# Gate as z/2 (1 + tanh(z/2)) instead of silu(z) in the dense expert passes of a four-layer gated kernel

**Trace summary.** One profiled execution on the slowest core, in us unless ns is written; L12 is line 12 of the kernel. 1 busy time (PEld: TensorE's weight loads), 2 busy tenths in 40 slices (PEclk: granted clock), 3 DMA queues, 4 the chain that ended last, 5 costly groups with the idle time before them and its releaser, 6 DMA issues.

```text
span 996.5 us, 17173 instructions
## 1 busy us (share of the span) xinstructions
PE 849.1 (85%) x6369; PEld 527.2 (53%) x6369; DVE 669.8 (67%) x1410; ACT 531.7 (53%) x852; POOL 307.4 (31%) x253
## 2 busy tenths in 40 slices
PE   5867999867478787888879999888889899999997
PEld 3334556454346565564545555555445556565654
DVE  6986988789735787275364588758777657744444
ACT  5923345446346887055668643664446885433332
POOL 2002343312763556203045661102445335100000
PEclk9978999988789999796989999999999999999999
DMA  8951443202366875502014452112445445433332
GB/s 291 368 166 39 144 128 109 94 17 73 134 230 208 257 236 162 183 35 64 2 64 128 127 175 84 59 34 64 135 152 160 128 128 167 151 96 108 99 98 88
DMA packets 60367, 129.12 MB, mean 130 GB/s; under 512 B 9315, under 2 KB 25073, under 8 KB 60290
## 3 DMA queue, kind: packets, MB, share of 16 engines
q1 hardware_dynamic: 55682, 119.17, 38.7%
q0 software_dynamic: 4608, 8.94, 2.4%
HBM read 83.95 MB, written 48.27 MB: 133 GB/s over the span
## 4 chain that ended last, share of the span: by engine, by line
PE 45%; DVE 20%; issue 14%; ACT 11%; POOL 5%; DMA 4%; SPq 0%; POOLq 0%; ACTq 0%; DVEq 0%
PE ps L1477 18%; PE ps L1493 9%; DMA arena<-seats 3%; POOL seats L737 2%; PE ps L1856 2%; DVE x L2367 2%; PE ps L1564 2%; PE ps L1842 1%; PE ps L1776 1%; POOL arena L706 1%; ACT arena L1322 1%; DVE ctx_sb L2351 1%; DVE stats L2063 1%; PE ps L1421 1%; PE ps L1750 1%
## 5 line engine op out<-in xcount | busy, mean ns | idle before, releaser
L1477 PE MATMUL ps<-turned_buf,wb 128*128 128x512 f16 x576 | 134.3, 382 | 2.5 <-DVE ctx_sb L2351 2.0
L1477 PE MATMUL ps<-turned_buf,W 128*128 128x512 f16 x576 | 134.0, 383 | 2.5 <-POOL W L759 1.3
L2351 DVE SCALAR_TENSOR_TENSOR ctx_sb<-ps,ctx_sb 128x512 f32<-128x512 f32 x96 | 66.2, 689 | 100.7 <-PE ps L1477 73.0
L2358 DVE TENSOR_TENSOR ctxT<-ctx_sb,ctxT 128x512 f16<-128x512 f32 x96 | 73.0, 761 | 64.0 <-ACT ctxT L1033 63.5
L1033 ACT ACTIVATE ctxT<-ctx_sb 128x512 f16<-128x512 f32 x96 | 60.2, 627 | 96.2 <-DVE ctx_sb L2351 96.1
L756 POOL TENSOR_SCALAR W<-W 128x768 f32<-128x768 f32 x32 | 69.7, 2178 | 130.8 <-ACT wb L1045 67.0
L1025 ACT ACTIVATE ctx_sb<-ps 128x512 f32<-128x512 f32 x96 | 57.2, 596 | 95.9 <-PE ps L1477 95.7
L1421 PE MATMUL ps<-turned_buf,W 128*128 128x512 f16 x360 | 87.7, 397 | 3.4 <-issue 2.7
L1477 PEld LDWEIGHTS ps<-turned_buf,W 128*128 128x128 f16 x576 | 55.9, 99 | 64.0 <-issue 4.9
L1477 PEld LDWEIGHTS ps<-turned_buf,wb 128*128 128x128 f16 x576 | 55.7, 99 | 63.6 <-DVE ctx_sb L2351 3.4
L744 POOL DMA_INDIRECT slots<-arena x64 | 64.3, 1005 | 52.7 <-ACT arena L1096 39.5
(11 more groups left out here) (423 smaller groups left out, 1675.2 us busy)
## 6 DMA issues: line engine op xcount, KB each, us to landing
W<-in_w SPq DMA_DIRECT2D x75, 384.0 KB, 3.6
seats<-k_st SPq DMA_DIRECT2D x8, 1152.0 KB, 10.9
arena<-seats SPq DMA_DIRECT2D x32, 288.0 KB
kept<-W SPq DMA_DIRECT2D x24, 384.0 KB, 4.1
kept<-wb SPq DMA_DIRECT2D x24, 384.0 KB, 4.2
W<-kept SPq DMA_DIRECT2D x24, 384.0 KB, 3.0
wb<-kept SPq DMA_DIRECT2D x24, 384.0 KB
wb<-in_w SPq DMA_DIRECT2D x16, 384.0 KB, 3.6
```

The lines of the kernel that those rows point to most:

```text
L1477: last = nc.tensor.matmul(bank(4 + n), w4[k % 4][:, w, n * D + c * P:n * D + (c + 1) * P], x16[:, i, c, half * HALF:(half + 1) * HALF], st ...
L2351: nc.vector.scalar_tensor_tensor(h_g[:, g % 2, :], bank(5), 1.0 / WSCALE, h_s[:, g % 2, :], ALU.mult, ALU.mult).then_inc(sem("gated"), 1)
L2358: nc.vector.tensor_tensor(h_16[:, g % 2, 1, :], h_g[:, g % 2, :], h_16[:, g % 2, 0, :], ALU.subtract)\
```

**Old kernel.**

| what | value |
|---|---|
| time, median of 3 runs | 996.9 us (994.83 to 997.45) |
| the profiled execution: time; span | 998.29 us; 996.5 us |
| busy share of the span: TensorE, VectorE, ScalarE, GpSimd | 85%, 67%, 53%, 31% |
| table loads of ScalarE at the silu of the passes | 22, 1283 ns each |
| table loads at the Exp instructions between them (L1322, L1205, L1245, L1336) | 10, 8, 2, 2 |

**Reference program.**

```python
# third layer
mid = jax.nn.silu(gate) * up
out = jnp.einsum('ebtf,efd->ebtd', mid, Wd)
return jnp.einsum('bte,ebtd->btd', weights, out)
# fourth layer
for e in range(n_exp):
    g = jax.nn.silu(x @ gate_w[e].T)
    u = x @ up_w[e].T
    y = g * u @ down_w[e].T
    out = out + y * w[:, e:e + 1]
```

**Modification.** In all 96 steps ScalarE writes tanh(z/2) instead of silu(z) into h_s. VectorE gets one more instruction in each step, h_s = (h_s + 1) * bank 4, and its multiplication with the up sums takes the factor 0.5/WSCALE^2. The next step's gate matmuls wait for that added instruction (semaphore gate_read) instead of for ScalarE's.

```diff
+        def by_tanh(p, k):
+
+            return p < len(PASS) and k < NT[PASS[p][0]]
+
+        def gates_read(g):
+
+            return sum(by_tanh(p, k) for p in range(4) for k in range(NT[PASS[p][0]]) if PASS_AT[p] + k < g)
+
+        def last_by_tanh(g):
+
+            return any(by_tanh(p, k) for p in range(4) for k in range(NT[PASS[p][0]]) if PASS_AT[p] + k == g - 1)
...
-                nc.scalar.activation(h_s[:, g % 2, :], bank(4), ACT.Silu, scale=1.0 / WSCALE).then_inc(sem("silu_done"), 1)
+                form, factor = (ACT.Tanh, 0.5) if by_tanh(p, k) else (ACT.Silu, 1.0)
+                nc.scalar.activation(h_s[:, g % 2, :], bank(4), form, scale=factor / WSCALE).then_inc(sem("silu_done"), 1)
...
-                for n, read, done in ((0, "silu_done", "gate_mm"), (1, "gated", "gu_done")):
-                    if g:
-                        pe.wait_ge(sem(read), HALVES + g)
+                for n, done in ((0, "gate_mm"), (1, "gu_done")):
+                    if n == 0 and last_by_tanh(g):
+                        pe.wait_ge(sem("gate_read"), gates_read(g))
+                    elif g:
+                        pe.wait_ge(sem("gated" if n else "silu_done"), HALVES + g)
...
                 dve.wait_ge(sem("silu_done"), HALVES + g + 1)
+                if by_tanh(p, k):
+                    nc.vector.scalar_tensor_tensor(h_s[:, g % 2, :], h_s[:, g % 2, :], 1.0, bank(4), ALU.add, ALU.mult)\
+                        .then_inc(sem("gate_read"), 1)
+                    dve.wait_ge(sem("gate_read"), gates_read(g + 1))
                 dve.wait_ge(sem("gu_done"), HALVES + g + 1)
                 if g >= 2:
                     dve.wait_ge(sem("h_lo"), HALVES + g - 1)
-                nc.vector.scalar_tensor_tensor(h_g[:, g % 2, :], bank(5), 1.0 / WSCALE, h_s[:, g % 2, :],
-                                               ALU.mult, ALU.mult).then_inc(sem("gated"), 1)
+                nc.vector.scalar_tensor_tensor(h_g[:, g % 2, :], bank(5), 0.5 / WSCALE ** 2 if by_tanh(p, k) else 1.0 / WSCALE,
+                                               h_s[:, g % 2, :], ALU.mult, ALU.mult).then_inc(sem("gated"), 1)
```

**Outcome.** Slower: a run takes 0.76% more time than it did.

The changed kernel takes 1005.83 us (median of 12 runs), the kernel before 997.58 us in the same comparison: ratio 1.0076, 95% interval 1.0058 to 1.0095, so 0.8% slower. Forecast was 993.5 us with a range of 985 to 1003.

What follows compares the result with a forecast made beforehand. TensorE was taken to bound the lone passes; beside attention the limit changes among TensorE, VectorE and ScalarE. 997 us, minus 10 for removed table loads, plus 6.5 for the added VectorE instruction, gave 993.5 us, range 985 to 1003.

Steps and rivals of the forecast that it cites:

- Table loads go, because tanh and Exp share a table: At the passes' activations and attention's Exps: tanh and Exp need one load at the start, so the switching loads go.
- The count of 44: 22 loads at the silu line and 22 at the Exps go, 44 x 1.283 us = 56 us of ScalarE.
- The loads give back half of TensorE's idle time, 10 us: Overlap with attention, 497 to 562, 636 to 682, 765 to 840 us: half of 19.5 us idle returns, minus 10 us.
- The added instruction costs 6.5 us, since VectorE's own idle time takes up most: From 562 to 636 and 682 to 765 us: 30 steps add 21 us, VectorE's idle time absorbs most; plus 6.5 us.
- a forecast of 4: From 562 to 636 us, VectorE busy 61.8 of 74 us: the added instruction was estimated to cost 4 us.
- forecast were 2.5 us: From 682 to 765 us, VectorE busy 64.2 of 83 us: the added instruction was estimated to cost 2.5 us.
- The added instruction costs nothing where the passes run alone: Lone passes, about 38 steps: silu and the new instruction, 0.60 + 0.69 us, fit the 2.6 us before the next gate product.
- The way to a slower kernel that was named: In the two VectorE-heavy stretches, program order passes on 14 of 21 us, loads return 7: 1004 us; slower had chance 0.28.

**Why the prediction was wrong.**

The forecast was 997 us, minus 10 for removed table loads, plus 6.5 for the added VectorE instruction: 993.5 us, faster. Measured were 1005.83 us, slower by 0.8%. The main cause is the added VectorE instruction: with tanh but without that instruction the kernel takes 0.9930 of the time before, with it 1.0076, a difference of 14.6 us (give or take 3.5, an estimate from the intervals), and putting it into only the 28 steps of the two stretches where VectorE was fullest (steps 9 to 23 and 31 to 45, 562 to 629 and 688 to 767 us in the trace of before, called the full stretches below) costs 11.9 of them.

**Table loads go, because tanh and Exp share a table: right.** None is left at the passes. The count of 44 was one too high: 43 went, 55.2 us of ScalarE, as one load at an Exp stands ahead of the passes and stays. The Trainium skill, "ScalarE: Activation LUTs", section "Table sets: the hidden batching unit", lists tanh in the set whose anchor is exp; the trace agrees, with no load in 96 steps among the Exps. The section "What ACT_TABLE_LOAD costs" of that page puts a switch at about 2.66 us, drain included. Here the measurement decides for less: in the kernel before, a load of 1.28 us began at 513.06 us, 0.01 us after the instruction ahead of it ended, and the Exp behind it at 514.36, 1.30 us later.

**The loads give back half of TensorE's idle time, 10 us: right in kind, by the medians 3 us too large.** With tanh and without the added instruction the kernel won 7.0 us, with an interval of 4 to 10. Half of the idle time in each of three stretches was not how it came back: in the stretch of 767 to 822 us, where loads stood between attention's Exps and ScalarE was busy 46.6 of 55.2 us, TensorE's whole idle time of 4.5 us came back and a little more (5.2 us). From 497 to 562 us, with 9.0 us of idle time, 0.8 us came back (2.0 against a second trace of the old code). From 629 to 688 us nothing did (59.2 us before, 60.2 with tanh alone): in the step that was looked at, both loads of a pair ran while ScalarE had to wait for TensorE. The chain of waits from 636 to 682 us had named loads too (5.6% for those at L1322); the load that ended at 660.31 us was followed by an Exp whose matmuls had ended at 660.29, and a load in the chain is no gain where these two end together.

**The added instruction costs 6.5 us, since VectorE's own idle time takes up most: this is the step that failed.** It costs 14.6 us. The price of one instruction was right (0.69 us forecast, 0.683 measured), the stretches were the right ones, and the share that is passed on was mis-sized: 28 instructions of 0.683 us are 19.1 us, of which 11.9 came through (give or take 4), 62% and not 31%. By the traces the first full stretch was sized about right, 4.8 us for a forecast of 4. The second was not: forecast were 2.5 us, and with tanh in place it took 74.0 us without the added instruction and 82.9 with it, 8.9 us more. Idle time of an engine that works in program order can be used only at the place where it lies. The timeline of the changed kernel shows a step of the first full stretch with none at the place that counts:

```profile
604.24 0.60 ACT L1038 ACTIVATE ctx_sb<-ps 128x512 f32<-128x512 f32 x1 [0.25 <-PE ps L1492]
...
604.75 0.69 DVE L2377 TENSOR_TENSOR ctxT<-ctx_sb,ctxT 128x512 f16<-128x512 f32 x1
605.36 1.66 DVE L2386 SCALAR_TENSOR_TENSOR x<-ps,arena,x 128x256 f32<-128x256 f32 x4
...
606.38 1.52 PE L1508 MATMUL ps<-W,ctxT 128*128 128x256 f16 x12 [0.88 <-DVE x L2386]
...
608.12 0.25 DVE L2809 SCALAR_TENSOR_TENSOR arena<-arena,tg_ffn 128x32 f32<-128x32 f32 x1
608.40 0.69 DVE L2364 SCALAR_TENSOR_TENSOR ctx_sb<-ctx_sb,ps 128x512 f32<-128x512 f32 x1
609.12 0.69 DVE L2370 SCALAR_TENSOR_TENSOR ctx_sb<-ps,ctx_sb 128x512 f32<-128x512 f32 x1
...
609.23 2.75 PE L1492 MATMUL ps<-turned_buf,wb 128*128 128x512 f16 x12 [1.33 <-DVE ctx_sb L2364]
609.73 1.40 DVE L2078 BATCH_NORM_STATS2 stats<-x 128x6 f32<-128x256 f32 x4
609.85 0.63 ACT L1046 ACTIVATE ctxT<-ctx_sb 128x512 f16<-128x512 f32 x1 [5.01 <-DVE ctx_sb L2370]
```

Tanh ends at 604.84, but VectorE comes to the step only at 608.40, behind the remainder of the step before, the sum into x and the router's small operations. The gate product of the next step waits 1.33 us for it, and ScalarE 5.01 us for the product behind it.

**The added instruction costs nothing where the passes run alone: nearly right.** Steps 54 to 95, which begin beside the end of attention, took 166.7 us with it and 165.9 with tanh alone; from step 66 on the steps keep 3.90 us in the traces before and after.

**That the later release of bank 4 is the loss** is what TensorE's waits suggest: 10.6 us of idling end with the added instruction. As the main cause it fell: with the added instruction kept on VectorE but reading no bank 4, so that ScalarE frees the bank, the kernel took 1.0092 of the time before, and TensorE waited 28.2 us for VectorE's instructions, where it waited 27.8 in the changed kernel and 16.2 with tanh alone. A part of up to about 2 us is not excluded.

**The way to a slower kernel that was named**, two thirds of 21 us passed on and 7 us won, 1004 us, is what happened, within 2 us: 62% of 19.1 us in the full stretches, 7.0 us won. Slower had been given a chance of 0.28. The trace of before would not have given the sizes by VectorE's share in the chain of waits: from 562 to 636 us VectorE's rows are 48 of the chain's 74 us and half of the added work came through; from 682 to 765 us they are 25 of 83, and for 9.6 us of added work the steps took 8.9 us longer.

**TensorE's clock has a share in the second full stretch, which the prediction did not name.** That stretch took 78.8 us in the trace of before and 74.7 in another trace of the same code. Its steps in these two traces and in the changed kernel (length, then busy us of PE, PEld, DVE, ACT and POOL, granted clock, DMA):

```profile
687.85:766.69 78.84, 68.53 (x450) 38.91 (x449) 60.19 (x112) 39.78 (x60) 39.63 (x25) 0.94 0.47 140
692.36:767.02 74.66, 64.44 (x450) 36.69 (x449) 58.91 (x112) 39.80 (x60) 39.31 (x25) 1.00 0.49 148
696.72:779.58 82.86, 68.34 (x450) 38.94 (x449) 70.93 (x128) 37.24 (x57) 40.03 (x25) 0.94 0.45 134
```

The two traces of the old code differ in how long the same 450 matmuls kept TensorE busy, at a granted clock of 0.94 and of 1.00; its idle time is 10.3 and 10.2 us. So the 4.0 us between the traces of before and changed, both at 0.94, are added idle time (14.5 us against 10.3). With tanh alone TensorE was busy 65.5 us at 0.98 and idle 8.5: of the 8.9 us that the added instruction costs against it, 6.0 are idle time and 2.8 are slower matmuls. Over all eight traces TensorE's idle time in these steps is 13.5 to 15.3 us in the four kernels that have the added instruction there and 8.5 to 10.3 in the four that do not. Whether the instruction brings the lower clock about is not shown, as the trace of before has it too.

**What to carry to other kernels.**

Work moved off one engine is worth only what its place gives back, and work put on another costs what that engine's program order passes on. Do not take the receiving engine's idle time in a stretch as room for it: here VectorE had 11 of 66 us and 19 of 79 us idle, and 62% of the added work came through. Look in the timeline for idle time at the place where the new instruction would stand. In the step looked at here a table load cost nothing, as the activation behind it waited for a matmul that ended with the load. When an idle engine's wait names a newly added instruction, repeat the work without the dependence before blaming the dependence.

**What the runs showed of the hardware.**

TensorE's granted clock dropped behind a gap of its own work. In the kernel before it was busy 1.28 of the 4 us from 724 to 728 and was then granted 0.62 (between its levels of 1.2 and 2.4 GHz, 0.5 and 1.0 of full speed) for 4.5 us:

```profile
724.00:728.00 4.00, 1.28 (x6) 0.39 (x4) 3.97 (x6) 1.33 (x2) 2.53 (x2) 1.00 0.16 35
728.00:732.50 4.50, 4.41 (x19) 2.33 (x20) 4.02 (x8) 0.63 (x1) 0.00 (x0) 0.62 0.50 167
```

At the same place with tanh alone it was busy 4.02 of 5.4 us and kept 1.00:

```profile
725.00:730.40 5.40, 4.02 (x25) 2.10 (x24) 5.12 (x12) 1.98 (x4) 3.42 (x2) 1.00 0.28 57
730.40:739.00 8.60, 8.27 (x61) 5.40 (x60) 4.46 (x7) 5.65 (x8) 3.77 (x2) 1.00 0.57 187
```

In the changed kernel TensorE was busy 1.27 us of the 5 from 735 to 740 and was granted 0.66 in the next 5. So, in these traces, a wait of TensorE for VectorE was charged twice, once as the gap and once as slower matmuls behind it: the 12 gate and up matmuls after the gap took 3.92 us in the kernel before, where others in that chain of waits take 2.6.
